# Attention scores per head: from zero-padded full-array products to 32-row strips

## What was changed

The padded tiles are gone. q and k of a chunk are split together, unpadded, in one ScalarE and one VectorE operation of 128 partitions x 1024 elements (before: five operations each). The score of a head is then a product of its 32 rows alone: k's 32x128 as weights, q's 32x128 streamed, on the strip of 32 array rows that the partitions imply. Neighbouring products go to different strips, and strip `j` writes PSUM bank `j`, so a bank now holds head `j` of all four tiles. That makes 48 products of 128 columns for 12 of 512. All scores of a chunk now stand together and wait for the context of the chunk before (the banks are shared); in the first half of a step the turn of that context comes ahead of them, where it stood between their halves. The two memsets of the padding fall away.

```diff
-            def spread_high(chunk, parity, c):
-                for j in range(HG):
-                    rows = slice(HD * j, HD * (j + 1))
-                    act.activation(qpad_h[rows, :, j], qk[rows, parity, :, 0, c * CH:(c + 1) * CH], ACT.Copy)
-                act.activation(k_h[:], qk[:, parity, :, 1, c * CH:(c + 1) * CH], ACT.Copy).then_inc(pad_h_ready, 1)
+            def qk_high(chunk, parity, c):
+                act.activation(qk_h[:], qk[:, parity, :, :, c * CH:(c + 1) * CH], ACT.Copy).then_inc(split_h_ready, 1)
...
             def mask_scores(chunk):
-                for n, g in enumerate(SCORE_ORDER):
-                    dve.wait_ge(scores_done, 4 * chunk + n + 1)
-                    dve.tensor_tensor(masked[:, g], bank[g][:, :].rearrange("p (j t) -> p j t", j=HG),
-                                      causal[:].unsqueeze(1).broadcast_to((P, HG, CH)), ALU.mult)\
+                for j in range(HG):
+                    dve.wait_ge(scores_done, 4 * chunk + j + 1)
+                    dve.tensor_tensor(masked[:, :, j], bank[j][:, :].rearrange("p (g t) -> p g t", g=KC),
+                                      causal[:].unsqueeze(1).broadcast_to((P, KC, CH)), ALU.mult)\
                        .then_inc(masked_ready, 1)
...
-            def spread_low(chunk, parity, c):
-                dve.wait_ge(pad_h_ready, chunk + 1)
-                for j in range(HG):
-                    rows = slice(HD * j, HD * (j + 1))
-                    dve.tensor_tensor(qpad_l[rows, :, j], qk[rows, parity, :, 0, c * CH:(c + 1) * CH],
-                                      qpad_h[rows, :, j].bitcast(F32), ALU.subtract)
-                dve.tensor_tensor(k_l[:], qk[:, parity, :, 1, c * CH:(c + 1) * CH], k_h[:].bitcast(F32),
-                                  ALU.subtract).then_inc(pad_l_ready, 1)
+            def qk_low(chunk, parity, c):
+                dve.wait_ge(split_h_ready, chunk + 1)
+                dve.tensor_tensor(qk_l[:], qk[:, parity, :, :, c * CH:(c + 1) * CH], qk_h[:].bitcast(F32),
+                                  ALU.subtract).then_inc(split_l_ready, 1)
...
-            def scores(chunk, places):
-                for n in places:
-                    g = SCORE_ORDER[n]
-                    if n == 0:
-                        pe.wait_ge(pad_l_ready, chunk + 1)
-                    if n == 2 and not (isinstance(chunk, int) and chunk == 0):
-                        pe.wait_ge(ctx_ready, chunk)
+            def scores(chunk):
+                pe.wait_ge(split_l_ready, chunk + 1)
+                if not (isinstance(chunk, int) and chunk == 0):
+                    pe.wait_ge(ctx_ready, chunk)
+                for g in range(KC):
                     for q in range(3):
-                        last = pe.matmul(bank[g][:], (k_h, k_h, k_l)[q][:, g],
-                                         (qpad_h, qpad_l, qpad_h)[q][:, g].rearrange("p j t -> p (j t)"),
-                                         start=(q == 0), stop=(q == 2))
-                    last.then_inc(scores_done, 1)
+                        for j in range(HG):
+                            rows = slice(HD * j, HD * (j + 1))
+                            last = pe.matmul(bank[j][:, g * CH:(g + 1) * CH], (qk_h, qk_h, qk_l)[q][rows, g, 1],
+                                             (qk_h, qk_l, qk_h)[q][rows, g, 0], start=(q == 0), stop=(q == 2))
+                            if g == KC - 1 and q == 2:
+                                last.then_inc(scores_done, 1)
...
             def step(i, half, parity, first, has_x, has_proj):
                 n, other = i + 1, 1 - parity
-                scores(2 * i, (0, 1))
                 if not first:
                     if has_proj:
                         pe.wait_ge(hf_ready, 4 * n + 2)
                     else:
                         pe.wait_ge(k_rows_ready, 2 * i + 2)
                     turn_ctx(2 * i - 1, ring[0])
-                scores(2 * i, (2, 3))
+                scores(2 * i)
...
-                scores(2 * i + 1, (0, 1, 2, 3))
+                scores(2 * i + 1)
```

More of the change, by code:

```diff
@@ L49, in adaln_block @@
     MID = 1
-    SCORE_ORDER = (2, 3, 0, 1)
     TURN_AT = KF - 4
@@ L111, in adaln_block @@
         wg_full = at("wg_full", (P, KC, F), F32, stage_at)
-        qpad_h = at("qpad_h", (P, KC, HG, CH), F32R, stage_at + KC * F * 4)
-        qpad_l = at("qpad_l", (P, KC, HG, CH), F32R, stage_at + (KC * F + KC * HG * CH) * 4)
-        assert KC * F == KC * 3 * C and HG * CH == C
+        assert HG * CH == C
+        qk_h = at("qk_h", (P, KC, 2, CH), F32R, stage_at + KC * F * 4 + KC * C * 4)
+        qk_l = at("qk_l", (P, KC, 2, CH), F32R, stage_at + KC * F * 4 + KC * C * 4 + KC * 2 * CH * 4)
         phase1_at = top[0]
@@ L128, in adaln_block @@
         v_rows = sb("v_rows", (P, 2, 2, H * HV), F32)
-        k_h = sb("k_h", (P, KC, CH), F32R)
-        k_l = sb("k_l", (P, KC, CH), F32R)
         masked = sb("masked", (P, KC, HG, CH), F32)
@@ L234, in adaln_block @@
         v_ready = sem("v_ready")
[L235 to L238, removed]
+        split_h_ready = sem("split_h_ready")
+        split_l_ready = sem("split_l_ready")
         scores_done = sem("scores_done")
@@ L450, in _ @@
                 .then_inc(wqkv_mid_ready, 1)
-            pool.wait_ge(cols_ready, 1)
-            pool.memset(qpad_l[:].bitcast(F32), 0.0).then_inc(pad_l_cleared, 1)
             rstd_of(1)
@@ L560, in _ @@
                 elu(0, g, g % 2)
-            act.wait_ge(pad_h_cleared, 1)
             act.wait_ge(qk_ready, 4)
-            spread_high(0, 0, 0)
+            qk_high(0, 0, 0)
             turn_in(1, bank[2:4])
@@ L582, in step @@
                 act.wait_ge(scores_done, 8 * i + 4)
-                spread_high(2 * i + 1, parity, 1)
+                qk_high(2 * i + 1, parity, 1)
                 if has_proj:
@@ L593, in step @@
                     k_in(i + 1, 0, ring[0], 1 - parity)
-                if has_proj:
                     act.wait_ge(scores_done, 8 * i + 8)
                     act.wait_ge(qk_ready, 4 * i + 8)
-                    spread_high(2 * i + 2, 1 - parity, 0)
+                    qk_high(2 * i + 2, 1 - parity, 0)
                 if not has_proj:
@@ L855, in _ @@
             elu_sum(0, 1, 0)
-            dve.memset(qpad_h[:].bitcast(F32), 0.0).then_inc(pad_h_cleared, 1)
             elu_sum(0, 2, 0)
@@ L860, in _ @@
             elu_sum(0, 3, 0)
-            dve.wait_ge(pad_l_cleared, 1)
-            spread_low(0, 0, 0)
+            qk_low(0, 0, 0)
             dve.wait_ge(bias_rows_loaded, 32)
@@ L894, in step @@
                     elu_sum(i + 1, 0, other)
-                spread_low(2 * i + 1, parity, 1)
+                qk_low(2 * i + 1, parity, 1)
                 if has_proj:
@@ L930, in step @@
                 if has_proj:
-                    spread_low(2 * i + 2, other, 0)
+                    qk_low(2 * i + 2, other, 0)
                 if not has_proj:
```

## The program it belongs to

```
h = layernorm(x) * (1 + ca) + sa
q, k, v = split(h @ w_qkv.T + b_qkv)              # 16 heads x 32
q, k = elu(q) + 1, elu(k) + 1
context[t] = sum over s <= t of (q[t] . k[s]) v[s]
norm[t]    = sum over s <= t of (q[t] . k[s])
x = x + ga * ((context / (norm + 1e-6)) @ w_out.T + b_out)
h = layernorm(x) * (1 + cb) + sb
x = x + gb * ((silu(h @ wg.T) * (h @ wu.T)) @ wd.T)
```

## Baseline

| | |
|---|---|
| time, median of 3 runs | 2451.12 us (2450.63 to 2451.78) |
| span of the profiled execution | 2449.9 us, granted TensorE clock 0.995 |
| TensorE busy | 2413.3 us (99%) |
| VectorE busy | 1404.8 us (57%) |
| ScalarE busy | 896.7 us (37%) |
| chain that ended last | PE 96%, DVE 2%, ACT 1%, DMA 1% |
| of it the score products (L1088) | 7% |
| spread of q, low part (L715, VectorE) | 256 x 685 ns = 175.4 us |
| spread of q, high part (L537, ScalarE) | 256 x 628 ns = 160.7 us |
| causal mask of the scores (L706, VectorE) | 256 x 686 ns = 166.8 us |

### One profiled run, no edit

One profiled execution on the slowest core, in us unless ns is written; L12 is line 12 of the kernel. 1 busy time (PEld: TensorE's weight loads), 2 busy tenths in 40 slices (PEclk: granted clock), 3 DMA queues, 4 the chain that ended last, 5 costly groups with the idle time before them and its releaser, 6 DMA issues.

```text
span 2449.9 us, 37017 instructions
## 1 busy us (share of the span) xinstructions
PE 2413.3 (99%) x14078; PEld 2125.0 (87%) x14078; DVE 1404.8 (57%) x2728; ACT 896.7 (37%) x1698; POOL 159.0 (6%) x181
## 2 busy tenths in 40 slices
PE   6999999999999999999999999999999999999998
PEld 5899999999999999999999788888888888888887
DVE  7766666666676766667677344444444444444443
ACT  4645454545454544444443122222222222222221
POOL 3100000000000000000001000000000000000000
PEclk9999999999999999999999899999999999999999
DMA  5211101111111111111112311001111111111000
GB/s 211 99 55 35 57 32 54 36 50 42 43 48 39 52 39 52 39 52 39 52 40 91 104 35 35 18 17 34 34 34 34 34 34 34 34 34 34 6 28 35
DMA packets 56485, 115.09 MB, mean 47 GB/s; under 512 B 4352, under 2 KB 4352, under 8 KB 56192
## 3 DMA queue, kind: packets, MB, share of 16 engines
q1 hardware_dynamic: 53840, 105.14, 12.7%
q0 software_dynamic: 2608, 9.44, 1.1%
HBM read 81.01 MB, written 33.56 MB: 47 GB/s over the span
## 4 chain that ended last, share of the span: by engine, by line
PE 96%; DVE 2%; ACT 1%; DMA 1%; issue 0%; POOL 0%; SPq 0%; DVEq 0%; ACTq 0%
PE bank L1298 29%; PE bank L1057 16%; PE bank L1307 14%; PE bank L1126 8%; PE bank L1088 7%; PE bank L1065 7%; PE bank L1106 6%; PE bank L1113 2%; PE bank L1098 2%; PE bank L1121 1%; PE bank L1074 1%; PE bank L1286 1%; PE bank L1046 1%; DMA stage_m<-in_wmod_t 1%; ACT qpad_h L537 0%; DVE qpad_l L715 0%
## 5 line engine op out<-in xcount | busy, mean ns | idle before, releaser
L980 DVE TENSOR_TENSOR hid<-bank,sil 128x512 f32<-128x512 f32 x192 | 132.9, 692 | 586.0 <-ACT sil L637 586.0
L637 ACT ACTIVATE sil<-bank 128x512 f32<-128x512 f32 x192 | 114.9, 598 | 776.7 <-PE bank L1298 776.7
L1106 PEld LDWEIGHTS bank<-v_rows,masked 128*128 128x128 f32 x2048 | 335.7, 191 | 16.3
L1057 PE MATMUL bank<-hh,wqkv_h 128*128 128x256 f32 x1024 | 311.6, 304 | 5.8 <-DVE hl L689 4.3
L1057 PE MATMUL bank<-hl,wqkv_h 128*128 128x256 f32 x1024 | 310.5, 303 | 0.0
L1106 PE MATMUL bank<-v_rows,masked 128*128 128x33 f32 x2048 | 303.5, 239 | 0.0
L1298 PE MATMUL bank<-g_h,wg 128*128 128x512 f32 x768 | 301.3, 392 | 0.0
L1307 PE MATMUL bank<-wd,hid_h 128*128 128x512 f32 x768 | 300.3, 391 | 0.2 <-DVE hid_l L985 0.2
L1298 PE MATMUL bank<-g_l,wg 128*128 128x512 f32 x768 | 299.8, 390 | 0.0
L1298 PE MATMUL bank<-g_h,wu 128*128 128x512 f32 x768 | 299.2, 390 | 0.0
L1298 PE MATMUL bank<-g_l,wu 128*128 128x512 f32 x768 | 299.1, 389 | 0.0
(11 more groups left out here) (136 smaller groups left out, 4211.1 us busy)
## 6 DMA issues: line engine op xcount, KB each, us to landing
xb<-in_x SPq DMA_DIRECT2D x32, 512.0 KB, 4.0
xres<-in_x SPq DMA_DIRECT2D x64, 256.0 KB, 3.4
x_dram<-xres SPq DMA_DIRECT2D x64, 256.0 KB, 2.0
x1b<-x_dram SPq DMA_DIRECT2D x16, 1024.0 KB, 7.7
out_x<-y SPq DMA_DIRECT2D x15, 1024.0 KB, 5.2
piece<-in_w_ffn SPq DMA_DIRECT2D x32, 288.0 KB, 2.9
stage_m<-in_wmod_t SPq DMA_DIRECT2D x6, 1024.0 KB, 8.3
wg<-in_w_ffn POOLq DMA_DIRECT2D x1, 3072.0 KB, 12.1
```

Of the source, the lines that this page charges most:

```text
L637: act.activation(sil[:, k % 2], bank[4 + 2 * (k % 2)][:], ACT.Silu, scale=W_SCALE)\
L980: dve.tensor_tensor(hid[:, k % 2], bank[5 + 2 * (k % 2)][:], sil[:, k % 2], ALU.mult)\
L1057: last = pe.matmul(ring[b][:, s * TB:(s + 1) * TB], ws[q][:, k, s * C + g * P:s * C + (g + 1) * P], hs[q][:, k], start=(r == 0), stop=(r = ...
L1106: last = pe.matmul(bank[u][:, at_col:at_col + HV], masked[:, g, j], v_rows[:, parity, c, n * HV:(n + 1) * HV], start=False, stop=(n % (H / ...
```

## A guess before measuring

The prediction took TensorE to bound the kernel where the change acts. From 2451 us it took off 54 us (50 us in 31 steps, about 4 us at the first scores' wait): 2397 us, range 2355 to 2560 us.

## Timing with the edit

New time over old: 0.984, so faster.

The kernel takes 2412.1 us after the change (2411.5 to 2413.2, 4 runs) for 2451.3 us before, a ratio of 0.984 with a 95% interval of 0.9826 to 0.9854: 39 us faster, where 54 us had been forecast. The profiled execution spans 2409.8 us (before: 2449.9).

The account below looks back on a forecast made before the run.

Parts of the forecast that it names:

- Where TensorE binds: Attention, from 40 to 1240 us: TensorE is busy 1191 us and the chain of waits hardly leaves it.
- The scores' own time: Scores of a chunk on four strips: 1.6 us for 2.77 us, saving 1.2 us in a step's second half.
- The first half of a step: Context's turn moves ahead of all scores and waits for the first modulated half: about 0.4 us saved.
- The term that was mis-sized: Steps of the attention: 1.6 us saved in each of 31 steps, 50 us in all.
- the room for changes between strips and the full array: Scores of a chunk: 1.6 us taken instead of about 1.3 us, the room also covering issue.
- The start: Wait ahead of the first scores: about 4 us of the 4.5 us saved, because their split shrinks.
- The three chances: Whole kernel: faster 0.57, same 0.07, slower 0.36.
- The rival that did not come: Scores: the strips' weight loads run one after the other, 5.2 us a chunk, about 2620 us; slower had 0.36.

## Looking back

### Why the prediction was right, and 15 us too hopeful

**The main cause of the 39 us.** Four strips of the array work side by side. The 48 products of a chunk's scores take 1.49 us of TensorE's chain, for 2.77 us (twelve padded products). With the same 48 products in an order that stays on one strip, each took the 0.111 us that four take together, and the kernel took 2786 us (about half of that rise by a lower granted clock, an estimate); alternating two strips it took 2499 us; with four, 2412 us. At 1.21 us a step and 5.4 us in the start-up the change brings the 39 us. The Trainium skill ("TensorE: Matmul & The Clock Gate", Part 3) says that a weight load overlaps products in flight only on another row group, and gives 3.07x for four 32-row products of 512 columns. This case agrees that strips work side by side: at 128 columns, each product with a load of its own, the pace is four times that of one strip. On "only" the measurement differs: the projections use all rows, each with a load of its own, and at 256 columns they start 0.12 us apart, hardly more than half of a 512-column product's 0.227 us, so their loads run beside products on the same rows. Strip and bank changed together in all three orders, so a limit of the bank is not ruled out by them.

**Where TensorE binds.** The prediction said that TensorE's chain sets the end in the attention. It held: the chain after is 95% TensorE, and with the old spread operations put back on ScalarE and VectorE (some 160 us of work on each) the kernel took 2415.8 us for 2412.1 us, and a step 40.12 us in both.

**The scores' own time.** The prediction took the pace from a weight load with a narrow product on the full array, 0.109 us, divided by four strips, and added room: 1.6 us. Measured: 1.49 us. No row of the kernel before showed strips at work and the row it leaned on is float32, so that the pace came out within 2% (0.111 us) is in part luck. In the second half of a step it forecast 1.2 us saved; measured were 1.19 us in the stretch that holds the scores.

**The first half of a step.** The prediction saw that the turn of the context, moved ahead of all scores, would wait for ScalarE's modulated half, and left 0.4 us of gain. Measured: 0.31 us in the stretch that holds the scores, with 21.4 us of that wait in 30 steps. With the turn alone moved behind the scores the wait vanished and the kernel took 2396.2 us, 15.9 us less. So part of what the strips bring was spent on the order that came with them.

**The term that was mis-sized.** The forecast was 1.6 us a step; measured were 1.24 us in the step taken apart, 1.21 us in the mean. Too small was the room for changes between strips and the full array. The 1.6 us for a chunk held 0.27 us of it, over twelve times the pace. The second half of a step shows 0.47 us: 0.17 us within the scores' 1.50 us, 0.17 us ahead of them (the first score starts 0.52 us after the turn of k, for 0.35 us before) and 0.13 us behind them (the first product after the strips holds the next one up by 0.33 us for 0.23 us). The first half loses 0.13 us behind its scores as well, and its first score starts 0.58 us after the turn of the context, where 0.4 us had been allowed. So the halves kept 1.06 and 0.18 us, for 1.2 and 0.4 us. The Trainium skill ("TensorEngine Tiling (Array Packing)", Key Properties) says that a change of tiling mode drains TensorE; the 0.13 us at each return are in keeping with it, though the kernel before showed a slow first product at some other changes as well (0.32 us for 0.23 us after a turn), and no run here takes the changes alone. So 29 steps brought 35 us, where 31 steps of 1.6 us, 50 us, had been forecast.

**The start.** The forecast was 4 us for a shorter wait ahead of the first scores, and 1.6 us for the first step like any other: 5.6 us. Measured were 5.4 us for both, but from other parts, so that the agreement is luck. The wait fell only from 4.5 to 2.2 us (the split has one operation per engine for five). In the kernel before, the first scores then ran at the lower clock (granted 0.50 from 51.0 to 56.3 us, which is 1.2 GHz) and took 5.2 us; after the shorter wait they ran at 1.00 (48.4 to 50.0 us) and took 1.5 us, and the projections behind them got the low clock instead (0.50 from 50.7 to 53.6 us).

**The three chances.** Counting a change under 2% as none, the measured 1.6% falls to "same", to which the prediction gave only 0.07. Its forecast of 2.2% stood close to that bound, so the 15 us that a step's changes took decided between the two; the range, which reached to 2560 us, tells little by having held.

**The rival that did not come.** Strips that load one after the other would have made 5.2 us a chunk and about 2620 us. With neighbours forced onto one strip a chunk took 4.34 us at the full clock and the kernel 2786 us, the lower clock included: the danger was real, and only the order of the products keeps it away.

### What to carry to other kernels

A product whose contraction has only 32 rows need not be padded to the full array: put neighbouring products on different strips, with a bank for each, and count one load-plus-product pace for every four. Check the order of the inner loop first, since the same products on one strip cost nearly three times as much in the chain. Where a change shortens one stretch of a gapless engine, look at what the next instruction there waits for, and keep the shortened work where it fills that wait: here the move of one transpose was worth 16 of the 55 us to be had.

### What the runs showed of the hardware

- Products of 128 columns on one strip start 0.111 us apart, and a load with a 33-column product on the full array takes about the same 0.109 us. A 512-column product took 0.227 us, so that 128 columns alone would take about 0.06 us (an estimate, a quarter of it). The columns alone do not set the pace; a load of 128 columns of weights is what the two rows share. That the load sets it is a reading: no run changes the load or the columns by themselves, and on a strip a shorter load followed by its columns would give the same 0.111 us.
- The granted clock changed with the order of the same products. With the strips used one at a time TensorE was as busy as ever (1578 of 1600 us), yet the clock fell from 2.4 to 1.2 GHz within a chunk of scores and averaged 0.87 over the attention; with two strips in turn it was 0.98, with four 1.00. Why it fell, no run here shows.
